# A quantised down projection regrouped from eight block products into seven, on eight cores

## What was changed

Both operands of the down projection are cut in two along rows, hidden positions and columns, and each half of the output columns (1024 of 2048) is computed by seven products of blocks (the Winograd form of Strassen's scheme) instead of eight. A product is 22 hidden tiles x 4 row tiles, so there are 2 x 7 x 22 x 4 = 1232 matmuls of the same shape. Moving operands (weights) and stationary ones (gated values) are sums of blocks, made by VectorE (`moved`, `stationary`), in the order of `down_order`, which is also VectorE's order for combining the products (`drain`) and for scale and residual (`settle`). Zero points go to ScalarE (`centre`), which also copies three of the products out of PSUM (`keep_p1` to `keep_p3`). Weights come in pieces of four hidden tiles, and of two at a block's end, into 14 large and 3 small buffers; block 11 is loaded twice per half. The scratch memory for DMA descriptors is set to 8192 bytes.

```diff
-NGRP = 11
+DGRP = (4, 4, 4, 4, 4, 2)
+NB = len(DGRP)
+BLOCKS = ("11", "12", "22", "21", "11r")
+RELEASED = ("12", "11", "21", "22", "11r")
...
-DBANK = (6, 1, 7, 2, 0, 3, 4, 5)
+DBANK = ((6, 1, 7, 2), (0, 3, 4, 5))
+PSTAT = {0: ((0, 1), (1, 1), "add"), 1: ((0, 1), (0, 0), "sub"), 3: ((0, 0), (1, 1), "add"),
+         4: ((0, 0), (1, 0), "add"), 5: ((1, 0), (1, 1), "sub")}
+PMOVE = ("11", "11", "12", "11", "22", "22", "11r")
+NAR = 5
+NBR = 14
+def down_order(A, B, D, S):
+    for j in range(4):
+        A(0, 0, j)
+    for s in range(2):
+        A(s, 0, 4)
+        if s:
+            D(0, 6, 0)
+        A(s, 0, 5)
+        if s:
+            for r in range(1, 4):
+                D(0, 6, r)
+        for j in range(NB):
+            A(s, 1, j)
+            B(s, 1, j)
+        for j in range(4):
+            B(s, 2, j)
+        for r in range(4):
+            D(s, 1, r)
+        for j in range(3):
+            B(s, 3, j)
+            A(s, 3, j)
+        B(s, 2, 4)
+        B(s, 3, 3)
+        A(s, 3, 3)
+        B(s, 2, 5)
+        B(s, 3, 4)
+        B(s, 3, 5)
+        D(s, 2, 0)
+        D(s, 2, 1)
+        A(s, 3, 4)
+        D(s, 2, 2)
+        D(s, 2, 3)
+        A(s, 3, 5)
+        for r in range(4):
+            S(s, 2, r)
+        A(s, 4, 0)
+        A(s, 4, 1)
+        A(s, 4, 2)
+        A(s, 4, 3)
+        for r in range(4):
+            D(s, 3, r)
+        A(s, 4, 4)
+        A(s, 4, 5)
+        B(s, 5, 0)
+        A(s, 5, 0)
+        for r in range(4):
+            S(s, 3, r)
+            B(s, 5, r + 1)
+            A(s, 5, r + 1)
+        B(s, 5, 5)
+        for r in range(4):
+            D(s, 4, r)
+        A(s, 5, 5)
+        for r in range(4):
+            B(s, 6, r)
+            S(s, 1, r)
+        B(s, 6, 4)
+        B(s, 6, 5)
+        for r in range(4):
+            D(s, 5, r)
+            S(s, 0, r)
+            if s == 0:
+                A(1, 0, r)
+    for r in range(4):
+        D(1, 6, r)
...
+SUMS, STAT = down_counts()
+STATS = list(STAT)
+LOADS = [(s, b, j) for s in range(2) for b in BLOCKS for j in range(NB)]
+LOADS4 = [g for g in LOADS if g[2] < 5]
+LOADS2 = [g for g in LOADS if g[2] == 5]
+FREE4 = [(s, b, j) for s in range(2) for b in RELEASED for j in range(5)]
+FREE2 = [(s, b, 5) for s in range(2) for b in RELEASED]
+BEFORE = {g: FREE4[i - NBR] for i, g in enumerate(LOADS4) if i >= NBR}
+BEFORE.update({g: FREE2[i - 3] for i, g in enumerate(LOADS2) if i >= 3})
+PLACES = {g: i for i, g in enumerate(LOADS4[:NBR])}
+PLACES.update({g: NBR + i for i, g in enumerate(LOADS2[:3])})
+FILLS = {g: 1 for g in PLACES}
+for _g in LOADS:
+    if _g in BEFORE:
+        PLACES[_g] = PLACES[BEFORE[_g]]
+        FILLS[_g] = FILLS[BEFORE[_g]] + 1
...
-    nc = bass.Bass("TRN2", target_bir_lowering=False)
+    nc = bass.Bass("TRN2", target_bir_lowering=False, dynamic_dma_scratch_size=8192)
...
-    wd = [at(f"e_wd{i}", (94, 98, 102, 192, 196)[i], [128, 4 * 512], BF16) for i in range(5)]
-    rsl = [at(f"e_rsl{t}", 112 + 2 * t, [128, 512], F32) for t in range(OWN)]
-    sdb = at("e_sdb", 64, [128, M], F32)
-    ost = [at(f"e_ost{t}", 128 + 2 * t, [128, 512], F32) for t in range(OWN)]
+    guA = at("e_guA", 0, [128, 32 * 1024], BF16)
+    guB = at("e_guB", 144, [128, 12 * 1024], BF16)
+    wd = [at(f"e_wd{i}", (94, 98, 102, 206, 64, 68, 72, 76, 80, 84, 88, 184, 188, 168,
+                          106, 192, 92)[i], [128, 2048 if i < NBR else 1024], BF16)
+          for i in range(NBR + 3)]
+    ga = [at(f"e_ga{i}", (210, 194, 198, 202, 172)[i], [128, 2048], BF16) for i in range(NAR)]
+    rsl = [at(f"e_rsl{i}", (108, 110, 180, 182)[i], [128, 512], F32) for i in range(4)]
+    sdb = at("e_sdb", 176, [128, 1024], F32)
+    c21 = [at(f"e_c21{r}", 112 + 2 * r, [128, 512], F32) for r in range(4)]
+    c22 = [at(f"e_c22{r}", 120 + 2 * r, [128, 512], F32) for r in range(4)]
+    c12 = [at(f"e_c12{r}", 128 + 2 * r, [128, 512], F32) for r in range(4)]
+    c11 = [at(f"e_c11{r}", 136 + 2 * r, [128, 512], F32) for r in range(4)]
...
-        for i in range(4 * NGRP):
-            if i >= 5:
-                j = i - 5
-                if j % NGRP >= NGRP - 2:
-                    q.wait_ge(dt_mm, (j // NGRP + 1) * OWN)
+        def product_end(n, j):
+            if j < 5:
+                q.wait_ge(d_mm, 5 * n + j + 1)
+            else:
+                q.wait_ge(dt_mm, 4 * n + 4)
+        for s, b, j in LOADS:
+            g = (s, b, j)
+            if g in BEFORE:
+                s0, b0, j0 = BEFORE[g]
+                if b0 == "12":
+                    product_end(7 * s0 + 2, j0)
+                    q.wait_ge(sum_done, SUMS["B", s0, 3, j0])
+                elif b0 == "11":
+                    product_end(7 * s0 + 3, j0)
+                elif b0 == "21":
+                    q.wait_ge(sum_done, SUMS["B", s0, 6, j0])
+                elif b0 == "22":
+                    product_end(7 * s0 + 5, j0)
                 else:
-                    q.wait_ge(d_mm, (j // NGRP) * (NGRP - 2) + j % NGRP + 1)
-            else:
-                q.wait_ge(m_mm[6], NSET - 2 if i < 3 else NSET - 1)
-            q.dma_start(wd[i % 5].ap(), dwd[i]).then_inc(wd_in[i % 5], 16)
+                    product_end(7 * s0 + 6, j0)
+            elif b == "11" and j == 0:
+                q.wait_ge(m_mm[6], NSET - 2)
+            elif b == "11" and j == 4 or b == "12" and j == 0:
+                q.wait_ge(m_mm[1], NSET)
+            elif b == "12" and j == 1:
+                q.wait_ge(m_mm[6], NSET)
+            elif b == "22" and j == 3:
+                q.wait_ge(gu_done, 2 * HCN)
+            n = DGRP[j] * 512
+            q.dma_start(wd[PLACES[g]].ap(),
+                        bass.AP(dwd.tensor, GOFF[(s, b[:2], j)] * 128 * 512, [[n, 128], [1, n]])
+                        ).then_inc(wd_in[PLACES[g]], 16)
...
+        def bank_free(s, k, r):
+            if k == 0 and s:
+                e.wait_ge(p7_done, 4 * (s - 1) + r + 1)
+            elif k == 0:
+                if r == 0:
                     e.wait_ge(gu_done, 2 * HCN - 4)
                     e.wait_ge(c22_done, NSET - 1)
-                elif t < 8:
-                    e.wait_ge((t1_done, s2_done, c21_done, s5_done, c12_done, c11_done,
-                               c22_done)[t - 1], NSET)
-            elif mc4 == 0 and hcg == NGRP - 2 and hh == 0 and t == 0:
+                else:
+                    e.wait_ge((t1_done, s2_done, c21_done)[r - 1], NSET)
+            elif k == 1 and s:
+                e.wait_ge(p4_scaled, 4 * (s - 1) + r + 1)
+            elif k == 1:
+                e.wait_ge((s5_done, c12_done, c11_done, c22_done)[r], NSET)
+            elif k == 2:
+                e.wait_ge(p2_kept, 4 * s + r + 1)
+            elif k == 3:
+                e.wait_ge(p6_done, 4 * s + r + 1)
+            elif k == 4:
+                e.wait_ge(p3_kept, 4 * s + r + 1)
+                e.wait_ge(p3_done, 4 * s + r + 1)
+            elif k == 5:
+                e.wait_ge(p1_kept, 4 * s + r + 1)
+                e.wait_ge(p1_done, 4 * s + r + 1)
+            else:
+                e.wait_ge(p5_done, 8 * s + 2 * r + 2)
+        def operands(s, k, j):
+            if k in PSTAT:
+                e.wait_ge(sum_done, SUMS["A", s, k, j])
+            elif s == 0:
                 e.wait_ge(gu_done, 2 * HCN)
-            return e.matmul(bank(DBANK[t]), guT[hc].ap()[:, t * 128:(t + 1) * 128],
-                            wd[i % 5].ap()[:, hh * 512:(hh + 1) * 512],
-                            start=(hc == 0), stop=(hc == HCN - 1))
-        for mc4 in range(4):
-            for hcg in range(NGRP - 2):
-                e.wait_ge(ddeq_done, mc4 * NGRP + hcg + 1)
-                if hcg:
-                    for hh in range(4):
-                        for t in range(OWN):
-                            mm = down(mc4, hcg, hh, t)
-                else:
-                    for t in range(OWN):
-                        for hh in range(4):
-                            mm = down(mc4, hcg, hh, t)
+            if k in (0, 4):
+                e.wait_ge(cz_done, LOADS.index((s, PMOVE[k], j)) + 1)
+            else:
+                e.wait_ge(sum_done, SUMS["B", s, k, j])
+        def down(s, k, j, p, r):
+            if k in PSTAT:
+                left = ga[STAT[(s, k, j)] % NAR].ap()[:, p * 512 + r * 128:p * 512 + (r + 1) * 128]
+            else:
+                c = 512 * (k == 6) + 128 * r
+                left = gu(2 * (4 * j + p) + (k == 6), c, c + 128)
+            right = wd[PLACES[(s, PMOVE[k], j)]].ap()[:, p * 512:(p + 1) * 512]
+            return e.matmul(bank(DBANK[(7 * s + k) % 2][r]), left, right,
+                            start=(j == 0 and p == 0),
+                            stop=(j == NB - 1 and p == DGRP[j] - 1))
+        for s in range(2):
+            for k in range(7):
+                tail = 3 if s == 1 and k == 6 else 5
+                operands(s, k, 0)
+                for r in range(4):
+                    bank_free(s, k, r)
```

(259 more changed lines are left out.)

43 lines of the change are left out of this document (4 added, 39 removed).

## What the kernel has to compute

```python
def _qlinear(x, wq, scale):
    W = (wq.astype(jnp.float32) - 128.0) * scale[:, None]
    return jnp.einsum('bsd,hd->bsh', x, W)

# x: (4, 2048, 2048) float32; HID = 5632, DIM = 2048; wq_* int32 in 0..255
x = x + attention(layernorm(x))            # 4 groups x 4 heads of 128, causal, rope
h = layernorm(x)
gate = silu(_qlinear(h, wq_gate, s_gate))  # (.., 5632)
up = _qlinear(h, wq_up, s_up)
x = x + _qlinear(gate * up, wq_down, s_down)   # wq_down (2048, 5632)
```

## The kernel as it stood

| | |
|---|---|
| time, median of 3 runs | 1389.34 us (1389.16 to 1389.63) |
| profiled execution, span of the slowest core | 1388.3 us (cores 1383.4 to 1388.3) |
| TensorE matmul busy | 1348.3 us, 97% |
| VectorE busy | 849.9 us, 61% |
| ScalarE busy | 594.1 us, 43% |
| mean granted TensorE clock, by core | 0.996 to 0.998 |
| down projection (last 304 us): VectorE | 5 to 14 us busy in each 40 us |
| down projection: ScalarE | no instruction |
| down projection: DMA engines | 50 to 74% busy in each full 40 us |

### One profiled run, no edit

The page is one execution under the profiler, slowest core; times in us unless marked ns, Lnnn a source line. Parts: engine busy times, 40 slices in busy tenths (PEclk is TensorE's granted clock), DMA queues, the critical chain, the costliest instruction groups (busy, mean ns, idle before and its releaser), DMA issues.

```text
span 1388.3 us, 22345 instructions; the slowest of 8 cores (1383.4 to 1388.3 us)
## 1 busy us (share of the span) xinstructions
PE 1348.3 (97%) x7504; PEld 665.4 (48%) x7504; DVE 849.9 (61%) x1501; ACT 594.1 (43%) x694; POOL 125.0 (9%) x208
## 2 busy tenths in 40 slices
PE   2999999999999998999999999999999999999998
PEld 1455466666654443444444444444444444444443
DVE  5488577777774355887787878777787213031313
ACT  5575277777772344555545455544544000000000
POOL 1000021221110000000000000000001000000000
PEclk9999999999999998999999999999999999999999
DMA  7962133334125435444455444444455649485751
GB/s 209 231 233 46 31 62 62 62 64 80 27 45 169 176 129 118 85 82 83 90 91 92 91 88 82 83 84 91 91 92 106 142 75 201 77 186 90 163 112 64
DMA packets 40862, 145.27 MB, mean 105 GB/s; under 512 B 5040, under 2 KB 5168, under 8 KB 36656
## 3 DMA queue, kind: packets, MB, share of 16 engines
q0 software_dynamic: 24768, 90.19, 36.8%
q1 hardware_dynamic: 15984, 53.66, 12.2%
HBM read 217.23 MB, written 16.78 MB: 169 GB/s over the span
## 4 chain that ended last, share of the span: by engine, by line
PE 96%; DMA 2%; ACT 1%; DVE 0%; issue 0%; SPq 0%; ACTq 0%; DVEq 0%; POOLq 0%
PE ps L697 38%; PE ps L737 22%; PE ps L534 8%; PE ps L649 8%; PE ps L595 5%; PE ps L567 4%; PE ps L496 4%; PE ps L483 4%; DMA a_xst<-x_kv 1%; PE ps L459 1%; DMA a_wv<-w_v 1%; PE ps L664 1%; PE ps L549 1%; PE ps L606 0%; ACT a_PT L836 0%
## 5 line engine op out<-in xcount | busy, mean ns | idle before, releaser
L697 PE MATMUL ps<-c_x2T,d_ws 128*128 128x512 bf16 x1408 | 320.1, 380 | 1.4 <-ACT c_x2T L861 1.4
L737 PE MATMUL ps<-e_wd,d_gu 128*128 128x512 bf16 x1408 | 304.1, 379 | 0.0
L697 PE MATMUL ps<-d_xs,d_ws 128*128 128x512 bf16 x1056 | 243.3, 380 | 0.0
L697 PEld LDWEIGHTS ps<-c_x2T,d_ws 128*128 128x128 bf16 x1408 | 138.0, 98 | 168.5 <-issue 3.3
L737 PEld LDWEIGHTS ps<-e_wd,d_gu 128*128 128x128 bf16 x1408 | 137.8, 98 | 166.1
L847 ACT ACTIVATE d_ws<-d_ws,s_zpv 128x2048 bf16<-128x2048 bf16 x88 | 171.3, 1994 | 90.5 <-DMA d_ws<-w_gu 90.5
L836 ACT ACTIVATE a_PT<-ps,s_nbq 128x1024 bf16<-128x1024 f32 (+1 forms) x192 | 169.4, 904 | 45.7 <-PE ps L567 26.2
L697 PEld LDWEIGHTS ps<-d_xs,d_ws 128*128 128x128 bf16 x1056 | 103.6, 98 | 125.6 <-issue 1.9
L1158 DVE TENSOR_SCALAR e_wd<-e_wd 128x2048 bf16<-128x2048 bf16 x44 | 30.3, 694 | 196.6 <-DMA e_wd<-w_d 192.5
L1114 DVE TENSOR_TENSOR d_ws<-d_ws 128x1024 bf16<-128x1024 bf16 x220 | 138.1, 687 | 15.9 <-ACT d_ws L847 15.9
L534 PE MATMUL ps<-a_xlT,a_wq 128*128 128x512 bf16 x512 | 134.8, 379 | 0.6 <-DVE s_qmx L1001 0.5
(11 more groups left out here) (83 smaller groups left out, 1154.5 us busy)
## 6 DMA issues: line engine op xcount, KB each, us to landing
d_ws<-w_gu POOLq DMA_DIRECT2D x88, 512.0 KB, 7.2
e_wd<-w_d POOLq DMA_DIRECT2D x44, 512.0 KB, 5.3
a_xst<-x_kv SPq DMA_DIRECT2D x15, 1024.0 KB, 10.0
a_wq<-w_q POOLq DMA_DIRECT2D x16, 512.0 KB, 6.2
a_wo<-w_o POOLq DMA_DIRECT2D x16, 512.0 KB, 8.3
c_xo<-x_kv SPq DMA_DIRECT2D x8, 1024.0 KB, 6.9
r_buf<-c_rt SPq DMA_DIRECT2D x8, 1024.0 KB, 4.7
e_rsl<-r_buf SPq DMA_DIRECT2D x32, 256.0 KB, 7.1
```

The costliest lines, as they stand in the source:

```text
L697: mm = e.matmul(bank(m_bank(q, k)), wset[q % 3].ap()[:, w0 + c * 128:w0 + (c + 1) * 128], moving[k](c), start=(c == 0), stop=(c == 7))
L737: return e.matmul(bank(DBANK[t]), guT[hc].ap()[:, t * 128:(t + 1) * 128], wd[i % 5].ap()[:, hh * 512:(hh + 1) * 512], start=(hc == 0), sto ...
```

## Measured

New time over old: 1.0027, so close to no change.

| | before | after |
|---|---|---|
| device time, median of 20 runs | 1389.59 us | 1393.35 us |
| ratio, with 95% interval | 1 | 1.0027 [1.0017, 1.0036] |
| profiled execution, span of the slowest core | 1388.3 us | 1387.8 us |
| the eight cores' spans in it | 1383.4 to 1388.3 us | 1374.7 to 1387.8 us |
| mean granted TensorE clock, by core | 0.996 to 0.998 | 0.985 to 0.990 |

The change made the kernel slower by 0.27%, with 176 matmuls fewer. The profiled execution had a device time of 1389.32 us, the shortest of the changed kernel's runs, so its rows show the losses at their smaller end. The medians are over all 20 runs, while the ratios leave out the runs in which the cores of a die were slowed (4 of the 20 after, 6 of the 20 before), and the medians of the rest are 1389.3 and 1392.8 us.

A forecast was written before the change was run, and what follows sets the result against it. The prediction took the down projection's matrix products to bound the kernel where the change acts: 1389.3 - 38.0 (fewer matmuls) + 2 (late pieces) + 0.7 (last VectorE step) = 1354.0 us, 8 times in 10 between 1349.5 and 1366.

The forecast's parts named there:

- 176 matmuls fewer, 38.0 us off the path: Down projection: 1232 of 1408 matmuls remain, so 176 at 0.216 us, 38.0 us, leave the path if operands keep up.
- VectorE needs at most 245 us, ScalarE 124 us; both fit: Down stage: VectorE's sums (at most 151 us) and combinations and output steps (94 us), ScalarE's additions (110) and copies (14), fit 266 us.
- DMA: 234 us of work in 266 us; it fits on average, with little left: Down stage: 55 loads' worth at 3.1 us, 169 us, plus 65 us of other traffic, fit under 266 us of matmuls.
- VectorE keeps ahead, except for the fifth piece of block 22: 1 us each time, 2 us in all: VectorE's order against 19 us products: only this late-loaded piece, once per half, delays TensorE, perhaps 1 us each time.
- The walk: The forecast's check of VectorE's order against products of 19 us, with 5.2 us for the fifth piece of block 22 to land.
- One more VectorE step at the end, 0.7 us: Kernel's end: one more VectorE step follows the last matmul, adding 0.7 us.
- The halved scratch is hidden: DMA descriptor scratch: loads issued early should hide its halving; no time was added for it.
- The way to a slower kernel: 14 waits of 2.9 us, 1392 us: Down stage: each product waits at its border for a VectorE sum or queued load, 41 us in all; slower by over 0.2%: 0.05.

## Afterwards

### Why the prediction was wrong

The forecast was 1354 us, 39 us under what was measured; the kernel became 0.27% slower. The main cause: the new weight loads come in two bursts that fill the DMA engines (a busy share of 0.97 over 38 us and of 1.01 over 71 us), and weights, residual loads and stores that queue in them come late to engines that wait in order. With the bytes read by the weight loads halved (and their cast gone with them) and every instruction and wait of the order kept, the time fell from 1393.35 to 1358.21 us, and TensorE waited for at most 0.4 us in any core's down stage.

Point by point:

- *176 matmuls fewer, 38.0 us off the path.* Right. With the lighter loads the 1232 matmuls ran without a gap from 1077.7 to 1343.8 us, 266 us.
- *VectorE needs at most 245 us, ScalarE 124 us; both fit.* Right in size: a sum over 128x2048 took 1.22 us, under the bound of 1.37 (two pieces of 0.687), and ScalarE's 60 steps took 110.3 us. But fitting was not slack. With half of nearly all sums left out the kernel took 1380.25 us, 13 us less, and TensorE's wait for a bank (6.5 us in the profiled core) was gone from every core: a VectorE without slack passes the delay of a residual load on.
- *DMA: 234 us of work in 266 us; it fits on average, with little left.* This is the step that failed. The sum was nearly exact: the two queues took 51.0% and 19.9% of 319 us, 226 us, in which 51 of the 55 loads' worth fall, and a load cost 3.2 us of the engines where 3.1 was reckoned. The average was the wrong test. Five pieces of block 12 and four of the six of block 22 of the first half are issued within 6 us of the stage's start; for the second half 18 loads go out within 21 us, because GpSimd first waits 36 us for VectorE to free a buffer. Three of the 18 are of half size, so they are 16.5 loads' worth, and at 3.2 us 53 us of queue. Making 22 loads' worth of bytes lighter was worth 20.7 us for blocks 12 and 22, mostly inside the bursts, and 6.0 us for blocks 21 and 11r, mostly outside. The average is not nothing either: the first of the two saved 30 us of the engines' time and the second 21 us, but the gains lie further apart than that.
- *VectorE keeps ahead, except for the fifth piece of block 22: 1 us each time, 2 us in all.* The place was right and the size wrong: 7.3 and 3.4 us in the profile. The walk took each load as landed 5.2 us after its issue; in the burst the fourth piece took 36.1 us, which held VectorE, and so the issue of the fifth, about 6 us beyond where it stood in the run with lighter loads (1126.3 against 1119.9 us).
- *No wait of VectorE or ScalarE for a residual load or a store was priced.* Both run in order. In the profiled core three residual loads of 14.2, 21.6 and 25.7 us held VectorE for 12.2 us, and TensorE behind the second of them for 6.5 us; stores of 22.0 to 27.2 us held ScalarE for 13.8 us, and TensorE behind it for 7.9 us. With 28 of 32 residual loads left out the kernel took 1377.53 us and the first of these TensorE waits was gone from every core. That the stores cost 7.9 us stands in the trace alone; no run took them out.
- *The clock was not in the sum.* The down stage ran from 1077.8 to 1377.9 us, 300.1 us; less 266.1 us of matmuls and 25.4 us of waits, 8.6 us remain, lost almost wholly to matmuls behind the waits at the lower of the two levels (1.2 and 2.4 GHz). The granted clock is 0.53 in the 10 us in which the wait of 7.9 us ends and the next product begins:

```profile
1270.00:1280.00 10.00, 4.90 (x12) 1.75 (x13) 4.37 (x4) 8.63 (x6) 0.00 (x0) 0.53 0.11 44
```

  The Trainium skill, "TensorE: Matmul & The Clock Gate", "What's actually happening", says that the default state is throttled and that activity releases it. This case's trace agrees: 64 matmuls right behind that wait took 16.8 us where 64 took 14.0 us elsewhere.
- *One more VectorE step at the end, 0.7 us.* Too small. The profiled core ended 9.9 us after its last matmul, before 4.5 us. VectorE owes four banks three steps each, of about 2.07 us per bank, while TensorE ends a bank every 2.16 us, and it came to the first of them late, behind the steps of the product ahead. Its last one (the last row below) ends 5.8 us after the last matmul, at 1377.9 us; before it was 1.6 us.

```profile
1376.42 1.46 PE L962 MATMUL ps<-e_wd,e_guB 128*128 128x512 bf16 x6
...
1383.02 0.69 DVE L1578 TENSOR_TENSOR e_c<-e_c,e_c 128x512 f32<-128x512 f32 x1
```

- *The halved scratch is hidden.* Right as far as it was tried: set alone in the kernel before it gave 1389.58 us, ratio 1.0001 [0.999, 1.0011].
- *The way to a slower kernel: 14 waits of 2.9 us, 1392 us.* The time came out near this by luck, not in this way: there were five waits, four of them of 3.4 to 7.9 us and one of 0.3 us, at the places above, and the clock and the end came on top. In the profile: -38.0 + 25.4 + 8.6 + 5.4 us, and -1.9 us because the stage of this core began earlier than that of the core shown before (1077.8 against 1079.7 us), make -0.5 us: 1387.8 against 1388.3 us. The median run is 3 to 4 us above the profiled one, and no trace shows where those are.

What stays open: how much each of the three paths costs by itself. The gains of the runs overlap (16 us without the residual loads, 21 us with lighter loads of 12 and 22, 35 us with all of them lighter), and a run that spreads the issues evenly, at full weight, wasn't tried. So that the bursts cost is shown by making their loads lighter, and not yet by an order without bursts.

### What to carry to other kernels

Where a change makes transfers denser, don't compare their sum with the length of the stage; list the issues with the events that release them, and let each stretch between two deadlines carry its own sum (here 16.5 loads' worth of 3.2 us, released in 21 us, are 53 us of queue). Then give every load and store that shares those engines the landing time of the full queue, and see which in-order engine stands behind it: here, by the profile, 256 KB residual loads and stores stood behind 14.4 of the 25.4 us of waits. A TensorE wait costs more than its length, by the matmuls that follow it at the lower clock: 8.6 us on top of 25.4 us.

### What the runs showed of the hardware

- Small transfers wait along with the large ones although another engine issues them: a 256 KB residual load landed in 25.7 us and a 256 KB store in 25.9 us while the DMA share was about 1.0; the residual loads' median before was 7.1 us. The Trainium skill, "DMA: Bandwidth & Descriptors", "Issuing engines are not separate DMA queues", says that transfers started by the scalar, sync or gpsimd engine all run on the same 16 DMA engines and interleave. The trace agrees, by these landing times.
- A weight load's cost to the engines is not set by the bytes written alone. With the same 26.74 MB written and half the weight bytes read, the software queue's share of 319 us fell from 51.0% to 30.0%, which is 3.2 us for a 1 MB read and 1.9 us for a 512 KB read. The cast went away in the same edit, and the runs don't part the two.
- The cores came apart in pairs: in the changed kernel's profile neighbouring cores (0 and 1, 2 and 3, 4 and 5, 6 and 7) differ by 9.4 to 10.0 us in span, before by 1.8 to 4.3 us, and with the lighter loads by 0.4 to 4.6 us. What the two of a pair share was not measured.
